# Scores of two heads issued together, alternating between row groups of the array

## What was changed

`scores`, called in each step for one item, becomes `score_pair`, called in each even step for items n and n + 1. It issues the first query tile of both heads, then the second query tile of both, so that successive matmuls lie in different row groups of the array and in different banks. It waits until both items of the pair before have been masked. In layer 1 the pair is issued behind the transposes of the step, in layer 0 ahead of them, as before. The matmuls, their shapes and the banks are the same.

```diff
-            def scores(it, n):
-                b, h = att.place(n)
-                out = bank[n % SCORE_BANKS]
+            def score_pair(it, n):
                 group = it + n // ITEMS
                 if n % att.block_items == 0:
                     for w in "qk":
                         unit_ready(att.unit_of(w, (n % ITEMS) // att.block_items), group)
                 if not (isinstance(it, int) and it == 0 and n < SCORE_BANKS):
-                    pe.wait_ge(s.masked, FIRST + it * ITEMS + n - SCORE_BANKS + 1)
+                    pe.wait_ge(s.masked, FIRST + it * ITEMS + n - SCORE_BANKS + 2)
                 for qt, (lo, wd) in enumerate(att.cols):
-                    tok = b * SEQ + qt * P
-                    if att is att0:
-                        r = slice(32 * (h % QUAD), 32 * (h % QUAD) + 32)
-                        q = qs0[r, h // QUAD, tok:tok + P]
-                        k = ks0[r, h // QUAD, b * SEQ:b * SEQ + wd]
-                    else:
-                        r = slice(HD1 * (h % 2), HD1 * (h % 2) + HD1)
-                        q = q1[r, h // 2, tok:tok + P]
-                        k = k1[r, h // 2, b * SEQ:b * SEQ + wd]
-                    ins = pe.matmul(out[:, lo:lo + wd], q, k, start=True, stop=True)
-                ins.then_inc(s.scores, 1)
+                    for i in range(2):
+                        b, h = att.place(n + i)
+                        out = bank[(n + i) % SCORE_BANKS]
+                        tok = b * SEQ + qt * P
+                        if att is att0:
+                            r = slice(32 * (h % QUAD), 32 * (h % QUAD) + 32)
+                            q = qs0[r, h // QUAD, tok:tok + P]
+                            k = ks0[r, h // QUAD, b * SEQ:b * SEQ + wd]
+                        else:
+                            r = slice(HD1 * (h % 2), HD1 * (h % 2) + HD1)
+                            q = q1[r, h // 2, tok:tok + P]
+                            k = k1[r, h // 2, b * SEQ:b * SEQ + wd]
+                        ins = pe.matmul(out[:, lo:lo + wd], q, k, start=True, stop=True)
+                        if qt == len(att.cols) - 1:
+                            ins.then_inc(s.scores, 1)
...
             def step_of(it, step, items, ahead):
-                if step < items:
-                    scores(it, step)
+                if att is att0 and step < items and step % 2 == 0:
+                    score_pair(it, step)
                 if 0 <= step - att.lag < items:
                     turn(it, step - att.lag)
+                if att is att1 and step < items and step % 2 == 0:
+                    score_pair(it, step)
```

## The program it belongs to

```python
# layer 0: HD = 8, the mask hides padded keys
scores = jnp.einsum('bhqd,bhkd->bhqk', Q, K) * scale
scores = jnp.where(attn_mask, jnp.float32(-1000000000.0), scores)
probs = jax.nn.softmax(scores, axis=-1)
ctx = jnp.einsum('bhqk,bhkd->bhqd', probs, V)
...
# layer 1: HD = 64, causal and padded
scores = jnp.einsum('bhsk,bhtk->bhst', Q, K) / math.sqrt(Q.shape[-1])
attn = jax.nn.softmax(jnp.where(allowed, scores, NEG), axis=-1)
heads = jnp.einsum('bhst,bhtv->bhsv', attn, V)
```

## Where the time went without the edit

| | us |
|---|---|
| median of 3 runs | 1172.62 |
| lowest, highest | 1170.22, 1179.11 |
| profiled execution, its own time | 1168.99 |
| profiled execution, span of the trace | 1167.2 |
| PE busy in the span | 1089.4 (93%) |
| DVE busy | 704.8 (60%) |
| ACT busy | 574.8 (49%) |
| POOL busy | 386.4 (33%) |

### Profiler output for the unedited kernel

The page is one execution under the profiler, slowest core; times in us unless marked ns, Lnnn a source line. Parts: engine busy times, 40 slices in busy tenths (PEclk is TensorE's granted clock), DMA queues, the critical chain, the costliest instruction groups (busy, mean ns, idle before and its releaser), DMA issues.

```text
span 1167.2 us, 23680 instructions
## 1 busy us (share of the span) xinstructions
PE 1089.4 (93%) x7288; PEld 836.8 (72%) x7288; DVE 704.8 (60%) x2722; ACT 574.8 (49%) x1567; POOL 386.4 (33%) x515
## 2 busy tenths in 40 slices
PE   4999898989999999999899899899987999999997
PEld 2556465657899999986567567567666877788786
DVE  2687777885232324246765765755775675867755
ACT  3788686974444443447564555554641323223221
POOL 2677585865500001004543532532464100000000
PEclk8599898999999999999899899989998999999999
DMA  7000000001000000000000000400000000000000
GB/s 251 18 2 10 1 30 1 0 1 64 1 1 0 0 0 1 1 1 10 2 1 2 10 0 0 192 0 0 1 2 1 1 10 0 0 9 0 10 2 10
DMA packets 10015, 18.81 MB, mean 16 GB/s; under 512 B 2512, under 2 KB 7632, under 8 KB 9168
## 3 DMA queue, kind: packets, MB, share of 16 engines
q1 hardware_dynamic: 9936, 17.91, 4.3%
HBM read 16.86 MB, written 1.05 MB: 15 GB/s over the span
## 4 chain that ended last, share of the span: by engine, by line
PE 79%; DVE 12%; issue 5%; POOL 1%; ACT 1%; DVEq 1%; DMA 1%; SPq 0%; ACTq 0%; POOLq 0%
PE bank L692 12%; PE bank L794 11%; PE bank L705 9%; PE bank L597 8%; PE bank L598 8%; PE bank L599 7%; PE bank L730 4%; PE bank L856 4%; PE bank L761 3%; PE bank L648 3%; PE bank L722 2%; PE bank L861 2%; DVE acc L1329 2%; DVE p L1226 1%; DVE xn L1094 1%
## 5 line engine op out<-in xcount | busy, mean ns | idle before, releaser
L486 POOL TENSOR_TENSOR p<-p,rden 128x512 f32<-128x512 f32 (+2 forms) x384 | 257.1, 690 | 271.3 <-DVE rden L1218 271.2
L958 ACT ACTIVATE p<-p,nmax 128x256 f32<-128x256 f32 (+1 forms) x512 | 240.8, 474 | 67.9 <-DVE nmax L1226 67.4
L1329 DVE SCALAR_TENSOR_TENSOR acc<-bank,combine,acc 128x128 f32<-128x128 f32 x384 | 108.0, 344 | 166.8 <-PE bank L794 124.2
L1226 DVE CUSTOM_DVE_ANT_0 p<-bank,mask 128x256 f32<-128x256 f32 (+1 forms) x512 | 175.9, 380 | 12.4 <-issue 12.2
L705 PE MATMUL bank<-ident,p 128*128 128x128 f32 x896 | 160.7, 300 | 4.6 <-issue 3.0
L1041 ACT ACTIVATE silu<-bank 128x512 f32<-128x512 f32 x108 | 64.3, 599 | 184.3 <-PE bank L599 182.5
L705 PEld LDWEIGHTS bank<-ident,p 128*128 128x128 f32 x896 | 98.2, 146 | 67.4 <-issue 47.7
L794 PEld LDWEIGHTS bank<-w,hidden 128*128 128x128 f32 x1152 | 134.0, 192 | 2.7
L794 PE MATMUL bank<-w,hidden 128*128 128x128 f32 x1152 | 134.2, 275 | 0.0
L1008 ACT ACTIVATE hidden<-bank 128x512 f32<-128x512 f32 x144 | 84.2, 599 | 98.3 <-PE bank L599 91.1
L692 PE MATMUL bank<-k,q 64*128 64x128 f32 (+1 forms) x512 | 123.3, 363 | 4.4 <-DVE nmax L1226 4.1
(11 more groups left out here) (154 smaller groups left out, 1766.5 us busy)
## 6 DMA issues: line engine op xcount, KB each, us to landing
w<-in_w SPq DMA_DIRECT2D x2, 2304.0 KB, 13.1
ctxT<-in_ctxT SPq DMA_DIRECT2D x8, 256.0 KB, 3.4
wgate<-in_wgate SPq DMA_DIRECT2D x1, 1728.0 KB, 8.5
wup<-in_wup SPq DMA_DIRECT2D x1, 1728.0 KB, 12.3
wdown<-in_wdown SPq DMA_DIRECT2D x1, 1728.0 KB, 15.9
wqkv<-in_wqkv SPq DMA_DIRECT2D x1, 1536.0 KB, 6.1
out<-resid SPq DMA_DIRECT2D x4, 256.0 KB, 2.3
resid<-in_x SPq DMA_DIRECT2D x1, 768.0 KB, 7.5
```

Of the source, the lines that this page charges most:

```text
L486: ins = pool.tensor_tensor(pn, pn, inv, ALU.mult)
L958: act.activation(pn, pn, ACT.Exp, bias=nmax[:, n % ITEMS, qt:qt + 1], scale=-1.0, accum_out=den[:, n % ITEMS, qt:qt + 1]).then_inc(s.exped, 1)
L1226: ins = dve.tensor_tensor_reduce(att.p[:, n % att.pbuf, lo:lo + wd], src[:, lo:lo + wd], mask, -1.0, -2 * NEG, ALU.add, ALU.min, accum_out ...
L1329: ins = dve.scalar_tensor_tensor(out=acc[:, t, :], in0=bank[b][:, t * D:(t + 1) * D], scalar=combine[:, t, out - 1:out], in1=acc[:, t, :], ...
```

## Measured

The kernel now needs 5.1% less time.

The kernel takes 1115.60 us (median of 4 runs, 1113.41 to 1116.59) against 1175.09 us (4 runs, 1170.22 to 1179.11) before. The ratio is 0.949, with a 95% interval of 0.9453 to 0.9527: 5.1% faster. Timed again beside the experiments, seven runs each time, the kernel before had medians of 1172.6 and 1175.4 us. The profiled execution has a span of 1114.8 us, 52.4 us less than before.

What follows compares the result with a forecast made beforehand. TensorE was taken to set the pace, until VectorE or the turn-around between them limits. Keeping 12 us in layer 0 and 36 in layer 1 gave 1172.6 - 48 = 1125 us; uncounted waits made it 1130, range 1104 to 1162 us.

Steps and rivals of the forecast that it cites:

- TensorE sets the pace where the change acts: Two steady stretches: TensorE busy 30.00 of 30 and 44.55 of 45 us, so shorter scores pay until VectorE or turn-around limits.
- Row groups overlap as column groups do: Score matmuls in different row groups were assumed to overlap like value products alternating between column groups, 0.067 us each.
- Layer 1 gives 49 us of score time and keeps 36: Layer 1 scores, 123.3 us busy, lose 49 us; with VectorE 67% busy, 36 us of that shortens the kernel.
- Layer 0 gives 35 us and keeps 12: Layer 0 scores, 69.6 us, halve at best, 35 us; VectorE is 79% busy, so mask waits leave 12 us.
- the new limit: Scores get shorter until VectorE limits: two masks per item, 0.76 us, some 2.3 us of its work per pair.
- How much is kept: Share of saved score time that shortens the kernel: 12 of 35 us in layer 0, 36 of 49 in layer 1.
- the 0.6: Layer 1: a pair of scores goes to about 0.6 of its time, suggested by twelve value products at 0.073 us each.
- The allowance for uncounted waits, 5 us,: Added for waits where VectorE has the layer norm to do, taking the forecast from 1125 to 1130 us.
- the sum before it: Time before the allowance for uncounted waits: 1172.6 - 48 = 1125 us.
- Without overlap, only the coupling would be left, 1198 us: Rival: row groups do not overlap, adding some 0.2 us in each of 128 pairs; slower by over 1%, chance 0.08.
- The coupling: Both masks of a pair must end before the next pair starts; some 0.2 us in each of 128 pairs without overlap.

## Review

### Why the prediction was right, and where it was not

The kernel went from 1172.6 us to 1115.6 us when the scores of two heads were issued as one block, a pair, with the two heads in different row groups of the array. The main cause is that score matmuls in different row groups run at the same time. With the pairs kept but both heads in one row group the kernel took 1159.4 us: 44 of the 57 us come from the overlap (37 to 57 by the lowest and highest runs). The other 13 us come from the pairing itself, whose interval is wide, 5 to 27 us. In TensorE's busy time with scores, which fell by 94.0 us (192.9 to 98.9), the overlap has 62.3 us. The other 31.7 us go with no overlap, since a block of two items' scores is 0.2 us shorter than two blocks. In layer 1 the pairing also moved the scores behind the transposes of their step, and no run has that move by itself.

- **TensorE sets the pace where the change acts.** Right: before the change it was busy for 20.00 of 20 us in a steady stretch of layer 0, and shortening its work shortened both attentions.
- **Row groups overlap as column groups do.** This was taken from the value products, which alternate between column groups, as no row showed it, and it held: two score matmuls of 0.38 us fill 0.39 us together. The Trainium skill, "TensorE: Matmul & The Clock Gate", section "Why this matters for your kernels", says that matmuls in distinct row groups run concurrently, with starts at most 4 ns apart. The trace agrees on the concurrency; the starts were 4 ns apart in layer 0 and 7 in layer 1.
- **Layer 1 gives 49 us of score time and keeps 36.** The term was too small: scores gave 60.3 us (123.3 to 63.0), a pair going to 0.51 of its time where 0.6 was forecast. But the overlap alone gave 42.0 of them (105.0 to 63.0), less than the forecast; the other 18.3 are the shorter block, which the forecast had left out. The layer became 45.1 us shorter, 75% of the 60.3, near the 73% forecast: waits for masks rose by 16.3 us, from 4.1 to 20.4. With pairs in layer 1 alone the kernel gained 45.5 us.
- **Layer 0 gives 35 us and keeps 12.** The scores gave 33.7 us, of which the overlap gave 20.3 (56.2 to 35.9). The layer was 9.2 us shorter in the traces, and leaving its pairs out costs 11.5 us. The reason was only half right. VectorE's masks were to be the new limit, and waits for them did rise by 19.5 us, at the change of groups above all, where one wait grew to 5.03 us. But waits for ScalarE's tiles rose too, by 6.7 us, and in the steady stretch ScalarE is nearly full, 19.88 of 20 us. Doing both masks of a pair first in layer 0 alone took 14 us of waits for masks away, 13.7 us of waits for other tiles of VectorE came in their place, and the kernel's time stayed within its scatter (1114.5 us). That fits a layer whose engines have no room left; what ScalarE alone holds back was not tried.
- **How much is kept** was put down for both layers with no step that leads from busy shares to 12 of 35 and 36 of 49, and the 0.6 was taken from value products of 0.073 us each with no time named to set them against. That the sizes came out near the measured values is in part luck.
- **The allowance for uncounted waits, 5 us,** was not needed. With the under-sized layer 1 it makes the gap between the 1130 us forecast and the 1115.6 us measured; the sum before it stood at 1125.
- **Without overlap, only the coupling would be left, 1198 us.** The coupling is that both masks of a pair must end before the next pair starts. This price had the wrong sign: with the coupling kept and no overlap the kernel took 1159.4 us, below the 1172.6 us of before. The coupling itself was sized about right, with 0.2 us in each of 128 pairs or 26 us: with no overlap the waits for masks rose by 19.9 us, from 15.4 to 35.3. The step that failed is that a block of scores costs only its matmuls. In layer 0 a pair in one row group takes 0.67 us and two separate items 0.86, in layer 1 1.50 and 1.70, and the busy time with scores fell by 31.7 us with no overlap at all. The sum of the two, 1172.6 + 19.9 - 31.7 = 1160.8 us, is near the 1159.4 us measured.

### What to carry to other kernels

Where matmuls contract over 32 or 64 rows and TensorE is the full engine, put matmuls of different row groups next to each other, here each with its own bank. Being neighbours in the stream was enough: alternating the two heads and issuing one after the other gave 1115.60 and 1115.61 us. Issue small matmuls of one kind in few longer blocks, where the waits allow it: even in one row group two items' scores in one block were 0.2 us shorter than in two, and the kernel gained 13 us by that with 20 us more of waits for masks. Count what the engines behind TensorE have left before counting the gain: here the layer with VectorE busy for 65% (219.46 of 339 us) became 45 us shorter for 60 us of scores, and the layer with VectorE at 76% and ScalarE at 78% 9 us for 34. A wait that shrinks after a reordering has to be looked for elsewhere before it is counted as a gain: with both masks of a pair done first, 23 us of waits for masks went, and the time did not fall (1119.4 us).

### What the runs showed of the hardware

- Matmuls of different row groups do not always start in program order. With both tiles of one head issued ahead of the other head's (128 columns, then 256), four matmuls of 128 columns started before any of 256, in all 64 pairs of layer 1. So the second head's first matmul overtook the first head's second tile: in the pair looked at, the first two starts are 13 ns apart and the first matmul of 256 columns starts 0.31 us later. With both heads in one row group the first two starts of the pair looked at are 0.21 us apart. The pair took the same 0.93 us as when issued alternating. The Trainium skill, "TensorE: Matmul & The Clock Gate", section "The mechanism", says that matmuls start and end strictly in program order. The measured starts differ for two row groups of 64 rows, and they decide; the ends in a trace are modelled and say nothing on it.
- Going from full-height matmuls to score matmuls and back costs time of its own. In layer 0, four score matmuls in one row group start 0.221, 0.118 and 0.120 us apart, and the transpose behind them starts 0.205 us after the last. The inner distances are near half of those at either end. In layer 1 the first two of 64 rows and 128 columns start 0.213 us apart and the next ones 0.112. Three transposes take 0.55 us behind scores (824.14 us of the kernel before) and 0.49 us behind projections, which are full-height like them (563.48 us of the changed kernel). That the height is what matters is argued from these rows; no run changes it alone.
